# Attention stage of a four-layer graph network: seven group buffers for gathered rows in place of four

## What was changed

The buffers for gathered rows become seven, with one semaphore each. `m68` is no longer a tile of its own: it becomes a view into `sq`, the tile of the squares, from its third column on.

```diff
@@ def gat_phase():
-            GW, NB = 14, 4
+            GW, NB = 14, 7
             NW = T // GW
...
                 sq = sb("sq", [P, GW, D], F32, c1)
+                m68 = sq[:, :, :].rearrange("p t d -> p (t d)")[:, 2 * D:2 * D + 5 * C].rearrange("p (k c) -> p k c", k=5)
...
                 sB = sb("sB", [P, CW], F32, c1)
-                m68 = sb("m68", [P, 5, C], F32, c1)
```

## The program it belongs to

```python
s_proj = jnp.einsum('nf,fhd->nhd', x, Ws) + bs
r_proj = jnp.einsum('nf,fhd->nhd', x, Wr) + br
se = s_proj[senders]
re = r_proj[receivers]
logits = jnp.einsum('ehd,d->eh', mish(se + re), aw) + ab[0]
lmax = jax.ops.segment_max(logits, receivers, num_segments=n)
ex = jnp.exp(logits - lmax[receivers])
denom = jax.ops.segment_sum(ex, receivers, num_segments=n)
alpha = ex / denom[receivers]
out = jax.ops.segment_sum(alpha[..., None] * se, receivers, num_segments=n)
...
x = _layernorm(x + _L2_gnn_ref(x, ..., src, dst), axis=-1)
```

## Baseline

| | us |
|---|---|
| median of three runs | 5449.81 |
| profiled execution, its own time | 5449.97 |
| its span in the trace | 5448.1 |
| VectorE busy | 3457.8 (63%) |
| GpSimd busy | 3635.1 (67%) |
| TensorE busy | 2924.0 (54%) |
| ScalarE busy | 2664.4 (49%) |
| gathers of the attention stage (L1619), busy | 418.4 |

### Profiler output for the unedited kernel

One profiled execution on the slowest core, in us unless ns is written; L12 is line 12 of the kernel. 1 busy time (PEld: TensorE's weight loads), 2 busy tenths in 40 slices (PEclk: granted clock), 3 DMA queues, 4 the chain that ended last, 5 costly groups with the idle time before them and its releaser, 6 DMA issues. The chain is left out here.

```text
span 5448.1 us, 53653 instructions
## 1 busy us (share of the span) xinstructions
PE 2924.0 (54%) x12670; PEld 2007.7 (37%) x12670; DVE 3457.8 (63%) x7637; ACT 2664.4 (49%) x7036; POOL 3635.1 (67%) x3545
## 2 busy tenths in 40 slices
PE   1878768996999712224888555517665122220000
PEld 1545445654666512223566344415443111110000
DVE  5899878886777535544333355566777677774554
ACT  2788735443666424454555455565544455551000
POOL 1777577774777347775777677746774676636776
PEclk9788889897999756665555555555555555555555
DMA  1444312221233384432333355563443444432222
GB/s 57 136 137 139 109 46 67 72 66 56 96 100 96 120 294 97 106 93 78 106 104 102 91 129 129 127 221 105 124 122 110 121 146 137 138 126 68 73 75 71
DMA packets 589051, 597.81 MB, mean 110 GB/s; under 512 B 397982, under 2 KB 478269, under 8 KB 581584
## 3 DMA queue, kind: packets, MB, share of 16 engines
q1 hardware_dynamic: 475616, 490.61, 28.5%
q0 software_dynamic: 113136, 103.92, 9.4%
HBM read 270.84 MB, written 323.46 MB: 109 GB/s over the span
## 5 line engine op out<-in xcount | busy, mean ns | idle before, releaser
L844 PE MATMUL pa<-hj,hp 128*128 128x392 f32 x1568 | 565.7, 515 | 41.4 <-DVE hj L1083 41.4
L2471 POOL DMA_INDIRECT gx<-rows,meta x392 | 414.1, 1056 | 200.3 <-issue 110.6
L831 POOL DMA_INDIRECT gv<-tab_m,meta x392 | 434.1, 1107 | 161.5 <-issue 119.2
L1619 POOL DMA_INDIRECT gx<-rows,meta x392 | 418.4, 1067 | 168.4 <-issue 118.9
L1339 POOL DMA_INDIRECT xo<-x_rows,meta x392 | 399.3, 1019 | 194.6 <-issue 119.2
L530 POOL DMA_INDIRECT xg<-in_x_dram,meta x392 | 397.8, 1015 | 144.3 <-issue 107.7
L831 POOL DMA_INDIRECT gv<-tab_s,meta x392 | 413.1, 1054 | 119.7 <-issue 119.7
L2689 POOL DMA_INDIRECT gx<-rows,idx x392 | 390.8, 997 | 136.9 <-issue 123.8
L2216 POOL DMA_INDIRECT gx<-rows,meta x392 | 384.3, 980 | 139.5 <-issue 119.2
L1989 POOL DMA_INDIRECT gx<-rows,meta x392 | 375.1, 957 | 131.9 <-issue 119.3
L2482 PE MATMUL bnp<-hq,meta 128*1 128x128 f32 x784 | 172.8, 412 | 498.8 <-ACT hq L2530 498.8
(11 more groups left out here) (544 smaller groups left out, 8827.5 us busy)
## 6 DMA issues: line engine op xcount, KB each, us to landing
sums<-acc SPq DMA_DIRECT2D x49, 1024.0 KB, 4.0
rows<-o SPq DMA_DIRECT2D x168, 224.0 KB, 2.1
srow<-srcT_d SPq DMA_DIRECT2D x56, 448.0 KB, 4.4
erow<-encT_d SPq DMA_DIRECT2D x56, 448.0 KB, 5.4
rows<-o SPq DMA_DIRECT2D x56, 448.0 KB, 3.6
lx<-rows SPq DMA_DIRECT2D x112, 224.0 KB, 3.0
gx<-rows,meta POOLq DMA_INDIRECT x1568, 3.0
sums<-acc SPq DMA_DIRECT2D x112, 224.0 KB, 2.4
```

The source lines that it names most:

```text
L831: pool.indirect_dma_start(out=gv[:, j:j + 1], out_offset=None, in_=tab_m if first else tab_s, in_offset=bass.IndirectOffsetOnAxis(ap=meta[ ...
L844: last = nc.tensor.matmul(pa[:, 0:T], hp[:, g % 2, t, :], hj[:, g % 2, t, :], start=False, stop=False)
L1619: pool.indirect_dma_start(out=gx[:, g % NB, t, :], out_offset=None, in_=T3s, in_offset=bass.IndirectOffsetOnAxis(ap=meta[:, j, SROW:SROW + ...
L2471: pool.indirect_dma_start(out=gx[:, c % NB, t, :], out_offset=None, in_=T4, in_offset=bass.IndirectOffsetOnAxis(ap=meta[:, c * GW + t, SRO ...
```

## Measured

Change in run time: -1.1%.

The changed kernel takes 5386.48 us (median of four runs, 5384.62 to 5397.1), the kernel before 5449.03 us in the same comparison: a ratio of 0.989, 95% interval 0.9872 to 0.9907. The gain is 62.6 us by the medians.

A forecast was written before the change was run, and what follows sets the result against it. The prediction took the gathers as the nearer limit, ahead of the arithmetic's 60 us: losing GpSimd's stop gave a gain of at least 46 us, perhaps a few more from denser gathers. It expected 5402 us, between 5389 and 5412.

The forecast's parts named there:

- The cause: GpSimd in the attention stage: with seven buffers its 45.88 us stop falls away whole; last gather about 46 us sooner.
- The step that failed: Attention loop's end: gathers are the nearer limit, so 46 us is the gain's floor; denser gathers may add a few.
- The figure for the arithmetic: Attention loop's messages: at 16.46 us each, the last would start at 4146 in place of 4205.9, 60 us sooner.
- The fear that gathers beside a faster arithmetic would slow: GpSimd's remaining 322 gathers: about 1.54 us each, giving back all 46 us: 5452 us; chance of within 0.2%, 0.04.
- The small tiles in the squares' tile: Boundary's tiles in the squares' tile: they add no wait, since VectorE writes them after it has read the squares.

## Afterwards

### Why the prediction was right in its direction and short in its sum

- **The cause was named rightly.** The kernel is faster because GpSimd no longer stands still (45.9 us) and, as a consequence, its gathers are shorter (14.6 us). With four buffers GpSimd had gathered four groups while the receiver rows were still being filled, and then stood still until the first message freed a buffer. With seven it never waits for a buffer (the idle time before its gathers falls from 168.4 to 122.8 us). That this head start, and nothing else in the change, is the cause is shown: seven buffers with only that stop put back take what the kernel before takes (5435.32 against 5438.41 us, ratio 0.9998, 0.9986 to 1.001), four buffers with only the small tiles moved do too (ratio 0.9999), and five buffers leave a stop of 30.0 us and give 22.5 us.
- **The step that failed** was the size of one term. The prediction took the gathers as the nearer limit, so that the end comes sooner by the stop of 46 us, and let the gathers' own time change by "a few" us only; 5402 us was forecast and 5386.48 measured, just under the stated range of 5389 to 5412. That time fell by 14.6 us (418.4 to 403.8), because fewer gathers were held up by VectorE, and for less long: 69 gathers longer than 1.0 us before, 53 after. The stop and the shorter gathers together make the 60 us by which the last gather came sooner (4170.3 to 4110.2 us), and the last message follows it by 35.0 us, before by 35.6. An estimate from these numbers: with 14.6 us more of gathers the last message would start at about 4160 us in place of 4205.9, which is the forecast's 46 us.
- **Why the gathers got shorter.** While gathers were late, VectorE waited between two of its operations for the logits and an exponential, so that its product for the mish started 6.90 us after the operation that centres the rows (4064.87 to 4071.77 us), and a gather began inside the product and was held. With rows ready the two lie 3.53 us apart (3943.43 to 3946.96), and that gather begins 0.07 us ahead of the product and passes. Twenty gathers were held there before, four after. That VectorE's spacing decides this is borne out by two runs: filling the idle gap with extra work, at four buffers, cut the gathers to 402.9 and 403.0 us too.
- **The figure for the arithmetic** came out to a microsecond, in part by luck. It was reckoned that at 16.46 us a group the last message would start at 4146 us; it started at 4145.2. But messages came every 16.3 us, somewhat faster than reckoned, and one interval of 18.55 us near the end, where gathers were late, gave back some 2 us. So both limits nearly meet: the gathers are still the later one at the end, by about 2 us, and the arithmetic has lost its slack. The latter is shown by two more reductions in each group: they cost nothing with four buffers (ratio 1.0001), but with seven they took the kernel back to 5444.2 us against 5441.49 us for the kernel before, with the last gather started by 4102.2 us and the last message at 4205.7.
- **The fear that gathers beside a faster arithmetic would slow** to 1.54 us each over the last 322 (46 us over 322 gathers on top of 1.39 is rather 1.53) did not come true: these 322 ran at 1.35 us each (3675.9 to 4110.2 us), faster than the 1.39 of the kernel before.
- **The small tiles in the squares' tile** cost nothing that could be told, as said: moved alone, with four buffers, they left the time as it was (ratio 0.9999, 0.9989 to 1.0009).

### What to carry to other kernels

When a producer runs ahead of a stage that can't start yet, a buffer is worth the time that the producer would stand still, but only up to the slack of the consumer: here 46 us of stop and a consumer with about 3 us of slack in each group whose rows came late. Work out both ends, the producer's and the consumer's at the pace that it shows where its input lies ready; and do not take the producer's time per item as fixed, since a consumer that no longer waits also changes which of its operations the producer runs into. Before adding work to an engine with slack, ask whether the slack is still there once the stop is gone: the same reductions were free with four buffers and cost the whole gain with seven.

### What the runs showed of the hardware

An indirect gather on GpSimd takes 0.94 us, with 0.30 us to the next; one that begins while VectorE runs an operation of 128x896 with both inputs in SBUF is held, and ends 0.81 to 0.83 us after that operation. In the kernel before, 69 gathers were so lengthened, by 47.5 us in all, 68 of them at four such operations (L1843, which scales the rows, 24; L1835, which centres them, 22; L1800, the product for the mish, 20; L1829, a product with the inverse sums, 2) and one at a copy. In the traces of all eight kernels 454 gathers began at least 0.05 us after the start and 0.2 us before the end of such an operation, and every one was held. With one input in PSUM it is otherwise: in the kernel before 43 gathers began as far inside operations of the same size with one input in SBUF and one in PSUM (L1796, L1819), and none was held. Nor was any of 26 that began inside a scan with one input in PSUM (L1823), nor, in the changed kernel, any of 21 that began 0.16 to 0.19 us into a reduction (L1839).

The Trainium skill states a rule for this in "SBUF — State Buffer", section "Who interferes with whom": "A DVE instruction with two SBUF inputs contends with a GpSimd instruction that reads SBUF". The rule bears on a gather, which takes its row numbers from the tile `meta` in SBUF. The traces agree: 1.80 us for a gather that began 0.11 us into L1835, 0.94 us for one that began 0.07 us ahead of L1800.

Not expected was how steady the pattern is. A held gather times the next ones anew, and in 24 of 28 groups one gather meets the same operation again: L1843 held 24 in the kernel before and 24 in the changed one. A shift of some tenths of a us in one place thus decides over 20 holds or 4. How the gathers' time would change under other spacings was not tried beyond these runs.
